# A fused language-model layer on one core: gathers that land in the residual's rows, and TensorE's loops written out

## The chip, the cores and the metric

The kernel runs on one core of one Trainium2 chip, in one launch. A core has TensorE (PE, with a separate row PEld for its weight loads), VectorE (DVE), ScalarE (ACT), GpSimd (POOL) and SyncE (SP), which here only issues transfers. The metric is the device time of one launch in microseconds (us), the median over runs. Lower is better.

## The reference

The input is 16 sequences of 128 token ids, a vocabulary of 8000 and a width of 256. In the order of the work:

```
h = base_weight.T[x] + (lora_A[x] @ lora_B)              # 256 + rank 16 columns per token
n = layernorm(h)
q, k, v, g = n @ Wq, n @ Wk, n @ Wv, n @ Wg              # 4 heads, dk 64, dv 128
gk = log_sigmoid(n @ gk_w1 @ gk_w2 + gk_b2) / 16         # gated linear attention, chunks of 64
o  = recurrence over the chunks (scores within one, a state between them)
h += (rms_norm(o) * g_norm_w * silu(g)) @ Wo
n2 = layernorm(h)                                        # 8 experts, each takes 16 positions of every sequence
h += (silu(n2 @ w1[e]) * (n2 @ w3[e])) @ w2[e]           # 256 -> 704 -> 256
```

Everything is float32. The kernel splits each operand of the large products in a high and a low part (`_hi`, `_lo`, of the type fp32r) and adds three products.

## The kernel before, in words

The order of the work is written out by hand, engine by engine, with semaphores between the engines.

**Opening and pairs.** The 16 sequences are taken in 8 pairs (`NP`). The table has 272 columns a row (`TW`): 256 of the embedding and 16 of the low rank. A gather fetches the 128 rows of one sequence, so each pair has two (`t` = 0 and 1); POOL issues them as indirect DMAs. An opening works on pair 0 alone. Then `step(i)`, for i from 0 to 7, works on four pairs at once: it embeds and normalizes pair i+1, projects pair i, does the output side of attention for pair i-1, and finishes pair i-2 (output projection, second residual, second norm, transposes). Each engine has its own `step`. On POOL a step is: the scale of the second norm (L435, L438), the scale of the first (L455, L458), the head scales `rr` (L443, L446), the gathers for pair i+2 (L416, L421), and the low part of a piece of the first expert's weights (`split_first`, L429). On PE it starts with the transposes of `xn` (L1177) and ends with those of `og` for t = 1 (L1123); in it are the output projection (L1041 to L1043 with `wo`), the scores (L1143), the transposes of the low-rank part of the next pair (`rank_of_next`, L1204), the low-rank product of this one (L1219, L1220), and the projections (L1041 to L1043). PE, DVE and ACT write out steps 0 to 2 and 7 and loop over 3 to 6 (`steps`); POOL loops over 3 to 5.

**Where gathered rows go.** The pair 0 goes into `open_G`, a part of the tile `og`. Every later pair goes into the one buffer `G`. POOL first copies the pair's two columns of ids to `ids_now` (L416) and waits until DVE has read the pair before out of `G` (`h_done`). DVE adds the low-rank product to `G` and writes the residual `Hres` (L901), 256 columns a row.

**Weights.** SP issues the attention weights in parts: q, k and the low rank first; V (L314, 512 KB) and G, the output gate (L315, 512 KB), when the gathers of pair 0 have landed; Wo when those of pair 1 have; then the first expert's (2.2 MB). ACT makes the high parts (L505), DVE the low ones (`wa_low`, L730; Wo in L944 to L948). In step 0 ACT converts V before it takes up the low-rank transposes of pair 1.

**Experts.** For each of the 8 experts and 6 chunks of 128 hidden columns, PE does `up` (L1041 to L1043) and two chunks later `down` (L1330 to L1333). ACT and POOL split the next expert's weights (L494 on POOL), DVE multiplies (L1011), splits the hidden values (L1019) and the down weights (L990). PE writes out experts 0 and 1 and loops over three pairs of experts.

Of the kernel before, what the change touches and what calls it, by code (L numbers as in the profile page):

```python
# [17 lines left out]
B, S, D = 16, 128, 256  # L18
VOCAB, RANK = 8000, 16
# [4 lines left out]
E, F = 8, 704  # L24
# [41 lines left out]
def layer_kernel(nc, ids, table, w_attn, w_o, low_rank, g_norm, w13, w2,  # L66
# [5 lines left out]
    with ctx:  # L72
# [29 lines left out]
        Hres = sb("Hres", [P, B, D])  # L102
        G = sb("G", [P, 2, TW])
# [19 lines left out]
        ids_now = sb("ids_now", [P, 2], i32)  # L123
# [19 lines left out]
        open_G = og[:, :, 0:TW]  # L143
# [21 lines left out]
        ids_sel, eps_set = sem("ids_sel"), sem("eps_set")  # L165
# [135 lines left out]
        def _(sp):  # L301
# [42 lines left out]
            def store_h2(j):  # L344
                sp.wait_ge(h2_done, j + 1)
                for t in range(2):
                    sp.dma_start(scratch[:, bass.ds(j, 1), t, :, :].rearrange("e o i d -> e (o i) d"),
                                 Hres[:, bass.ds(j * 2 + t, 1), :].rearrange("p o d -> p (o d)")).then_inc(h2_stored, 16)
# [40 lines left out]
        def _(pool):  # L389
# [17 lines left out]
            for t in range(2):  # L407
                nc.gpsimd.indirect_dma_start(
                    open_G[:, t, :], None, table,
                    bass.IndirectOffsetOnAxis(ap=ids_ok[:, t:t + 1], axis=0)).then_inc(open_gathered[t], 16)  # L410

            def gather(j):
                if on(j):
                    for t in range(2):
                        need(pool, gathered[t], 16 * (j - 1))
                    nc.gpsimd.tensor_copy(ids_now[:, :], ids_ok[:, bass.ds(j * 2, 2)]).then_inc(ids_sel, 1)  # L416
                    if not isinstance(j, int) or j > 1:
                        pool.wait_ge(h_done, j)
                    wait_apart(pool, ids_sel, j, pool_passed)
                    for t in range(2):  # L420
                        nc.gpsimd.indirect_dma_start(  # L421
                            G[:, t, :], None, table,
                            bass.IndirectOffsetOnAxis(ap=ids_now[:, t:t + 1], axis=0)).then_inc(gathered[t], 16)
# [24 lines left out]
            def step(i):  # L448
                if on(i - 2):
                    second_rstd(i - 2)  # L450
                if on(i + 1):
# [7 lines left out]
                    if not on(i - 1):  # L459
                        gather(j + 1)  # L460
                if on(i - 1):
# [3 lines left out]
                    if on(i + 1):  # L465
                        gather(i + 2)
# [3 lines left out]
            gather(1)  # L470

            for i in range(3):
                step(i)
            with pool.Fori(3, NP - 2) as i:
                step(i)
            for i in (NP - 2, NP - 1):
                step(i)
# [225 lines left out]
        def _(dve):  # L703
# [37 lines left out]
            def norm(src, j, stats, mv, bn_done, mv_done, rstd_done, xn_done):  # L741
                for t in range(2):
                    last = nc.vector.bn_stats(stats[:, t, :], src[:, bass.ds(2 * j + t, 1), :].rearrange("p o d -> p (o d)"))
# [8 lines left out]
            def normed(dst, src, j, mv, rstd, xn_done):  # L752
                for t in range(2):
                    last = nc.vector.tensor_scalar(  # L754
                        dst[:, t, :], src[:, bass.ds(2 * j + t, 1), :].rearrange("p o d -> p (o d)"),
# [51 lines left out]
            def second_residual(j):  # L807
                dve.wait_ge(wo_done, j + 1)
                rows = Hres[:, bass.ds(2 * j, 2), :]
# [25 lines left out]
            def open_h(t):  # L835
                dve.wait_ge(of(t, opening["lora"], lora_done), 1)
                dve.wait_ge(open_gathered[t], 16)
                nc.vector.tensor_tensor(Hres[:, t, :], open_G[:, t, 0:D], open_lora[t][:, t * D:(t + 1) * D],
                                        ALU.add).then_inc(of(t, opening["h"], h_done), 1)

            def one_bn(stats, t, row, ready, count, done):
                wait_apart(dve, ready, count, dve_passed)
                nc.vector.bn_stats(stats[:, t, :], Hres[:, row, :]).then_inc(done, 1)
# [5 lines left out]
            def one_normed(dst, t, row, mv, rstd, ready, count, done):  # L849
                dve.wait_ge(ready, count)  # L850
                nc.vector.tensor_scalar(dst[:, t, :], Hres[:, row, :], mv[:, t, 0:1], rstd[:, t:t + 1],
# [21 lines left out]
            def step(i):  # L873
# [22 lines left out]
                if on(en):  # L896
# [4 lines left out]
                    nc.vector.tensor_tensor(Hres[:, bass.ds(2 * j, 2), :], G[:, :, 0:D],  # L901
# [64 lines left out]
            def close_h2(t):  # L966
                dve.wait_ge(closing["wo"], t + 1)
                nc.vector.tensor_tensor(Hres[:, 2 * L + t, :], Hres[:, 2 * L + t, :], close_wo[t][:, t * D:(t + 1) * D],
# [431 lines left out]
```

## Time and profile before

| | |
|---|---|
| median of 3 runs | 271.16 us (270.92 to 272.79) |
| the profiled execution | 272.9 us, span 270.8 us |
| PE, PEld busy | 256.4 us (95%), 238.3 us (88%) |
| DVE, ACT, POOL busy | 213.0 us (79%), 175.2 us (65%), 113.1 us (42%) |
| granted TensorE clock | 1.000 over the span |
| DMA | 28.96 MB, mean 107 GB/s |

The span runs from the first instruction to the last; the time of an execution has some 2 us around it. PE is busy nearly throughout, and the span can be read along its row: from 0 to about 28 us the opening and step 0, then steps of 18.3 to 18.7 us to about 137 us, the last step and the closing to about 172 us, and the experts to 268 us.

### The profile page before, as it was taken

What the parts mean: (1) busy time and instruction counts of PE and PEld (TensorE: products, weight loads), DVE (VectorE), ACT (ScalarE), POOL (GpSimd) and SP (SyncE); (2) the same over time, 40 slices, a digit from 0 to 9 for tenths busy, and PEclk for the clock granted to TensorE, in tenths of its full rate; (3) what the DMA queues carried; (4) which work ended last, traced back from release to release, by engine and by line L of the source; (5) the groups of instructions that cost most, each with busy time, mean ns of one, the idle gap of its engine ahead of it and who ended that gap; (6) DMA issues with size and microseconds to landing.
All of it is one profiled execution on the core that took longest, in us unless ns stands there. A gap on an engine that the chain in (4) does not pass through costs nothing. (4 is left out here: it accounts for less than half of the span.)

```text
span 270.8 us, 6206 instructions
## 1 busy us (share of the span) xinstructions
PE 256.4 (95%) x1996; PEld 238.3 (88%) x1996; DVE 213.0 (79%) x458; ACT 175.2 (65%) x366; POOL 113.1 (42%) x143
## 2 busy tenths in 40 slices
PE   6569899999999999999999999999999999999994
PEld 6467788988979989889889789999999999999993
DVE  4647767887887778878876968489998989999963
ACT  4356757575875875676758731577786677768651
POOL 4403135145253453361511433276665765675500
PEclk9999999999999999999999999999999999999999
DMA  4558641102102102021001001694558393850211
GB/s 130 92 190 353 185 191 36 45 2 42 41 1 41 39 16 47 16 41 39 0 0 41 0 2 45 211 325 121 185 224 297 130 367 106 322 177 18 79 39 39
DMA packets 11522, 28.96 MB, mean 107 GB/s; under 512 B 1392, under 2 KB 6000, under 8 KB 11504
## 3 DMA queue, kind: packets, MB, share of 16 engines
q1 hardware_dynamic: 10736, 26.51, 28.4%
q0 software_dynamic: 768, 2.23, 4.8%
q8 instruction: 9, 0.15, 0.2%
q14 instruction: 9, 0.07, 0.1%
HBM read 24.54 MB, written 4.19 MB: 106 GB/s over the span
## 5 line engine op out<-in xcount | busy, mean ns | idle before, releaser
L494 POOL TENSOR_TENSOR e_lo<-raw,e_hi 128x512 fp32r<-128x512 f32 (+1 forms) x42 | 52.6, 1258 | 33.2 <-ACT e_hi L505 32.5
L1041 PE MATMUL bank<-x_hi,e_hi 128*128 (+1 forms) x176 | 49.2, 280 | 0.0
L1043 PE MATMUL bank<-x_hi,e_lo 128*128 (+1 forms) x176 | 48.9, 278 | 0.0
L1042 PE MATMUL bank<-x_lo,e_hi 128*128 (+1 forms) x176 | 48.9, 278 | 0.0
L505 ACT ACTIVATE e_hi<-raw 128x512 fp32r<-128x512 f32 (+2 forms) x96 | 46.9, 494 | 0.1
L505 ACT ACTIVATE o_hi<-og 128x256 fp32r<-128x256 f32 (+1 forms) x48 | 20.1, 419 | 23.3 <-DVE og L1011 23.1
L1041 PEld LDWEIGHTS bank<-x_hi,e_hi 128*128 128x128 f32 x176 | 33.1, 188 | 0.0
L1042 PEld LDWEIGHTS bank<-x_lo,e_hi 128*128 128x128 f32 x176 | 33.1, 188 | 0.0
L1043 PEld LDWEIGHTS bank<-x_hi,e_lo 128*128 128x128 f32 x176 | 33.0, 188 | 0.0
L1019 DVE TENSOR_TENSOR o_lo<-og,o_hi 128x256 fp32r<-128x256 f32 x40 | 28.7, 718 | 4.9 <-ACT o_hi L505 2.4
L990 DVE TENSOR_TENSOR e_lo<-raw,e_hi 128x256 fp32r<-128x256 f32 x42 | 32.3, 768 | 0.0
L1330 PE MATMUL bank<-e_hi,o_hi 128*128 128x256 f32 x96 | 27.4, 289 | 0.5 <-DVE o_hi L1019 0.5
L1041 PE MATMUL bank<-wa_hi,x_hi 128*128 128x512 f32 x64 | 26.6, 416 | 0.0
L1331 PE MATMUL bank<-e_lo,o_hi 128*128 128x256 f32 x96 | 26.5, 280 | 0.0
L1043 PE MATMUL bank<-wa_hi,x_lo 128*128 128x512 f32 x64 | 25.3, 395 | 0.0
L1042 PE MATMUL bank<-wa_lo,x_hi 128*128 128x512 f32 x64 | 25.2, 394 | 0.0
L1011 DVE TENSOR_TENSOR og<-am,bank 128x256 f32<-128x256 f32 (+1 forms) x48 | 19.9, 415 | 6.6 <-ACT am L683 5.8
L1333 PE MATMUL bank<-e_hi,o_lo 128*128 128x256 f32 x80 | 22.4, 280 | 0.0
L786 DVE SCALAR_TENSOR_TENSOR og<-bank,rr,sg 128x128 f32<-128x128 f32 x64 | 18.0, 344 | 4.2 <-POOL rr L446 3.4
L508 ACT ACT_TABLE_LOAD x16 | 20.5, 1283 | 1.1 <-PEq L1391 0.8
L505 ACT ACTIVATE lr_x<-bank 48x256 fp32r<-48x256 f32 (+2 forms) x17 | 5.4, 354 | 24.3 <-PE bank L1220 20.8
L683 ACT ACTIVATE am<-bank 128x256 f32<-128x256 f32 (+1 forms) x48 | 17.6, 367 | 4.9 <-PE bank L1043 4.6
(128 smaller groups left out, 695.8 us busy)
## 6 DMA issues: line engine op xcount, KB each, us to landing
raw<-w SPq DMA_DIRECT2D x16, 768.0 KB, 5.3
raw<-w SPq DMA_DIRECT2D x8, 640.0 KB, 5.5
scratch<-Hres SPq DMA_DIRECT2D x16, 128.0 KB
sg<-scratch SPq DMA_DIRECT2D x8, 256.0 KB, 4.8
out<-v_sb SPq DMA_DIRECT2D x8, 256.0 KB, 4.4
raw<-w_attn SPq DMA_DIRECT2D x2, 512.0 KB, 6.7
raw<-w_attn SPq DMA_DIRECT2D x1, 528.0 KB, 3.8
raw<-w_o SPq DMA_DIRECT2D x1, 512.0 KB, 4.1
```

The lines of the kernel that those rows point to most:

```text
L494: nc.gpsimd.tensor_tensor(e_lo[:, a:a + n], raw[1 - s][:, a:a + n], e_hi[:, a:a + n].bitcast(f32), ALU.subtract).then_inc(w13_lo_done, 1)
L505: return nc.scalar.activation(dst, src, ACT.Copy)
L508: act.add_instruction(mybir.InstLoadActFuncSet(name=nc.get_next_instruction_name(), engine=mybir.EngineType.Activation, act_func_set_id=n))
L990: nc.vector.tensor_tensor(e_lo[:, a:a + n], raw[1 - s][:, a:a + n], e_hi[:, a:a + n].bitcast(f32), ALU.subtract).then_inc(w2_lo_done, 1)
L1011: nc.vector.tensor_tensor(h32[0:r, w:w + ET], s_act[0:r, w:w + ET], up, ALU.mult).then_inc(mul_done, 1)
L1019: nc.vector.tensor_tensor(low, h32[0:r, w:w + ET], h_hi[0:r, w:w + ET].bitcast(f32), ALU.subtract).then_inc(hlo_done, 1)
L1041: mm(out, wh, xh, start=k == 0, stop=False)
L1042: mm(out, wh, xl, start=False, stop=False)
L1043: last = mm(out, wl, xh, start=False, stop=k == n - 1)
L1330: mm(y, h_hi[:, h], e_hi[:, a:a + D], start=c == 0, stop=False)
L1331: last = mm(y, h_hi[:, h], e_lo[:, a:a + D], start=False, stop=c == FC - 1)
L1333: last = mm(y, h_lo[:, h], e_hi[:, a:a + D], start=False, stop=False)
```

## The change

`G`, `open_G`, `ids_now` and the semaphore `ids_sel` go. `Hres` gets 272 columns a row, and every gather writes its pair's own rows of it, whose low-rank part lies behind the 256 columns. Every reader of `Hres` takes columns 0 to 256, DVE adds in place, and PE transposes columns 256 to 272. Since a pair has rows of its own, a gather waits neither for `h_done` nor for a copy of the indices. POOL issues the gathers of pairs 0 and 1 at once, and those of pair i+2 at the start of step i instead of near its end; in step 0 it first waits until the V and G weights have landed. POOL's and PE's steps are all written out, and PE's experts too. DVE, ACT and SP keep their loops.

```diff
-        Hres = sb("Hres", [P, B, D])
-        G = sb("G", [P, 2, TW])
+        Hres = sb("Hres", [P, B, TW])
...
-            def gather(j):
-                if on(j):
+            def gather(j):
+                if j > 1:
                     for t in range(2):
-                        need(pool, gathered[t], 16 * (j - 1))
-                    nc.gpsimd.tensor_copy(ids_now[:, :], ids_ok[:, bass.ds(j * 2, 2)]).then_inc(ids_sel, 1)
-                    if not isinstance(j, int) or j > 1:
-                        pool.wait_ge(h_done, j)
-                    wait_apart(pool, ids_sel, j, pool_passed)
-                    for t in range(2):
-                        nc.gpsimd.indirect_dma_start(
-                            G[:, t, :], None, table,
-                            bass.IndirectOffsetOnAxis(ap=ids_now[:, t:t + 1], axis=0)).then_inc(gathered[t], 16)
+                        pool.wait_ge(gathered[t], 16 * (j - 1))
+                for t in range(2):
+                    nc.gpsimd.indirect_dma_start(
+                        Hres[:, 2 * j + t, :], None, table,
+                        bass.IndirectOffsetOnAxis(ap=ids_ok[:, 2 * j + t:2 * j + t + 1], axis=0)).then_inc(
+                            of(j, open_gathered[t], gathered[t]), 16)
+
+            gather(0)
+            gather(1)
...
             def step(i):
+                if i == 0:
+
+                    pool.wait_ge(wa_v_in, 16)
+                    pool.wait_ge(wa_g_in, 16)
+                if i + 2 < NP:
+                    gather(i + 2)
                 if on(i - 2):
                     second_rstd(i - 2)
...
-                    nc.vector.tensor_tensor(Hres[:, bass.ds(2 * j, 2), :], G[:, :, 0:D],
+                    rows = Hres[:, bass.ds(2 * j, 2), 0:D]
+                    nc.vector.tensor_tensor(rows, rows,
                                             lora_ps[:, :].rearrange("p (t d) -> p t d", t=2), ALU.add).then_inc(h_done, 1)
...
-            steps(pe, step)
+            for i in range(NP):
+                step(i)
...
-            expert(0, 0, before=False)
-            expert(1, 1)
-            with pe.Fori(1, E // 2) as pair:
-                for s in range(2):
-                    expert(pair * 2 + s, s)
+            for e in range(E):
+                expert(e, e % 2, before=e > 0)
```

POOL's queue in the opening, up to the first norm of pair 1 (`veps`, `rstd`), before:

```order
L408 DMA og<-table,ids_ok 128x272 [waits ids_done,consts]
L408 DMA og<-table,ids_ok 128x272
L416 COPY ids_now<-ids_ok 128x2
L421 DMA G<-table,ids_now 128x272 [waits ids_sel]
L421 DMA G<-table,ids_now 128x272
L455 TENSOR_SCALAR veps<-mv 128x2 [waits rstd_done,mv_done]
L458 TENSOR_TENSOR rstd<-veps,minus_half 128x2 [waits xn_done,veps_done]
L416 COPY ids_now<-ids_ok 128x2 [waits gathered1,gathered0]
L421 DMA G<-table,ids_now 128x272 [waits h_done,ids_sel]
L421 DMA G<-table,ids_now 128x272
```

and in the change:

```order
L410 DMA Hres<-table,ids_ok 128x272 [waits ids_done,consts]
L410 DMA Hres<-table,ids_ok 128x272 x3
L410 DMA Hres<-table,ids_ok 128x272 [waits gathered0,gathered1,wa_g_in,wa_v_in]
L410 DMA Hres<-table,ids_ok 128x272
L454 TENSOR_SCALAR veps<-mv 128x2 [waits rstd_done,mv_done]
L457 TENSOR_TENSOR rstd<-veps,minus_half 128x2 [waits xn_done,veps_done]
```

The copy between the gathers of pairs 0 and 1 is gone, and the gathers of pair 2 stand before the norm of pair 1, behind the wait for the V and G weights.

POOL's queue from the head scales of step 2 on, before:

```order
L446 TENSOR_TENSOR rr<-ms,minus_half 128x4 [waits og_done,ms_done]
L416 COPY ids_now<-ids_ok 128x2 [waits gathered1,gathered0]
L421 DMA G<-table,ids_now 128x272 [waits h_done,ids_sel]
L421 DMA G<-table,ids_now 128x272
L429 TENSOR_TENSOR e_lo<-raw,e_hi 128x512 [waits w13_hi_done]
L474 UNCONDITIONAL_BRANCH
L474 ISA
L52 REGISTER_ALU [waits rstd2_done]
L435 TENSOR_SCALAR veps<-mv 128x2 [waits mv2_done]
```

and in the change:

```order
L439 TENSOR_TENSOR rr<-ms,minus_half 128x4 [waits og_done,ms_done]
L422 TENSOR_TENSOR e_lo<-raw,e_hi 128x512 [waits w13_hi_done]
L410 DMA Hres<-table,ids_ok 128x272 [waits gathered1,gathered0]
L410 DMA Hres<-table,ids_ok 128x272
L428 TENSOR_SCALAR veps<-mv 128x2 [waits rstd2_done,mv2_done]
```

The split of the expert's weights (`e_lo`) now follows the head scales at once, and the two gathers come behind it.

## Rows read from the trace of the kernel before

**Rows 1.** The page: engines; DMA queues; the chain that ended last, by engine.

```profile
PE 256.4 (95%) x1996; PEld 238.3 (88%) x1996; DVE 213.0 (79%) x458; ACT 175.2 (65%) x366; POOL 113.1 (42%) x143
...
q8 instruction: 9, 0.15, 0.2%
...
PE 37%; DVE 1%; issue 1%; ACT 0%; DVEq 0%
```

**Rows 2.** Waits of PE: engine, line, releaser, us in total, times, longest.

```profile
PE bank L1123 <- DVE og L786: 0.9, 5, 0.2
```

**Rows 3.** Timeline of PE, opening and step 1: start, us, instructions [idle before, releaser].

```profile
15.26 0.28 PE L1220 MATMUL bank<-x_lo,wr 128*48 128x256 f32 x1
17.43 0.38 PE L1204 MATMUL bank<-ident,G 128*16 128x128 f32 x2 [1.90 <-issue]
...
30.77 0.38 PE L1204 MATMUL bank<-ident,G 128*16 128x128 f32 x2 [0.69 <-issue]
```

**Rows 4.** Timeline of POOL, opening and step 0.

```profile
7.06 1.16 POOL L416 COPY ids_now<-ids_ok 128x2 int32<-128x2 int32 x1
...
10.31 0.95 POOL L421 DMA_INDIRECT G<-table,ids_now  x1 [0.30 <-issue]
23.67 0.19 POOL L455 TENSOR_SCALAR veps<-mv 128x2 f32<-128x2 f32 x1 [12.41 <-DVE mv L749]
```

**Rows 5.** Tile og up to 12 us, its two gathers: from issue to landing.

```profile
DMA to landing us min/median/max: 3.5/3.6/3.6
```

**Rows 6.** Tile G, its 14 gathers: from issue to landing.

```profile
DMA to landing us min/median/max: 3.3/3.7/7.0
```

**Rows 7.** Timeline of SP, opening: the issue of the V weights.

```profile
9.70 0.38 SPq L314 DMA_DIRECT2D raw<-w_attn  x1
```

**Rows 8.** Timeline of ACT, opening: high part of the V weights.

```profile
15.82 1.06 ACT L505 ACTIVATE wa_hi<-raw 128x1024 fp32r<-128x1024 f32 x1 [1.46 <-DMA raw<-w_attn]
```

**Rows 9.** Timeline of DVE, opening and the start of step 1.

```profile
6.96 1.22 DVE L730 TENSOR_TENSOR wa_lo<-raw,wa_hi 128x1024 fp32r<-128x1024 f32 x1
...
29.79 0.69 DVE L877 TENSOR_TENSOR x_lo<-bank,x_hi 128x512 fp32r<-128x512 f32 x1
```

**Rows 10.** Timeline of PE where steps 2, 3 and 5 begin.

```profile
44.33 0.38 PE L1177 MATMUL bank<-ident,xn 128*128 128x128 f32 x2
...
62.16 0.62 PE L1123 MATMUL bank<-ident,og 128*128 128x128 f32 x4
62.61 0.60 PE L1177 MATMUL bank<-ident,xn 128*128 128x128 f32 x4
...
99.33 0.61 PE L1123 MATMUL bank<-ident,og 128*128 128x128 f32 x4
99.89 0.65 PE L1177 MATMUL bank<-ident,xn 128*128 128x128 f32 x4
```

**Rows 11.** Line 938: duration ns min/median/max, first and last start us.

```profile
L938 DVE TENSOR_TENSOR e_lo<-raw,e_hi x6: 414/655/685, 65.1 to 154.0; - x4, 128x256 fp32r<-128x256 f32 x2
```

**Rows 12.** Timeline of POOL, step 4.

```profile
82.84 1.29 POOL L429 TENSOR_TENSOR e_lo<-raw,e_hi  x1
88.53 0.19 POOL L435 TENSOR_SCALAR veps<-mv 128x2 f32<-128x2 f32 x1 [4.40 <-DVE mv L749]
```

**Rows 13.** Timeline of DVE, step 4.

```profile
83.73 0.69 DVE L938 TENSOR_TENSOR e_lo<-raw,e_hi  x1
...
86.25 0.69 DVE L810 TENSOR_TENSOR Hres<-Hres,bank 128x512 f32 x1
```

**Rows 14.** Timeline of PE, step 4: last product of the output projection.

```profile
85.79 0.28 PE L1043 MATMUL bank<-wo_hi,o_lo 128*128 128x256 f32 x1
```

**Rows 15.** Timeline of PE, looped experts: a `down` after an `up`.

```profile
207.25 0.28 PE L1043 MATMUL bank<-x_hi,e_lo 128*128 x1
207.47 0.39 PE L1330 MATMUL bank<-e_hi,o_hi 128*128 128x256 f32 x1
```

**Rows 16.** Timeline of DVE, looped experts: the split before that `down`.

```profile
206.13 1.29 DVE L1019 TENSOR_TENSOR o_lo<-og,o_hi 128x256 fp32r<-128x256 f32 x1
```

More of the change, by code:

```diff
@@ L464, in step @@
                         head_scales(j, t)
-                    if on(i + 1):
-                        gather(i + 2)
                 if first_chunk(i):
                     split_first(i - 2)
[L470 to L476, printed above, removed]
+            for i in range(NP):
                 step(i)
@@ L742, in norm @@
                 for t in range(2):
-                    last = nc.vector.bn_stats(stats[:, t, :], src[:, bass.ds(2 * j + t, 1), :].rearrange("p o d -> p (o d)"))
+                    last = nc.vector.bn_stats(stats[:, t, :], src[:, bass.ds(2 * j + t, 1), 0:D].rearrange("p o d -> p (o d)"))
                 last.then_inc(bn_done, 1)
@@ L842, in one_bn @@
                 wait_apart(dve, ready, count, dve_passed)
-                nc.vector.bn_stats(stats[:, t, :], Hres[:, row, :]).then_inc(done, 1)
+                nc.vector.bn_stats(stats[:, t, :], Hres[:, row, 0:D]).then_inc(done, 1)
             def one_aggr(mv, stats, t, ready, count, done):
@@ L850, in one_normed @@
                 dve.wait_ge(ready, count)
-                nc.vector.tensor_scalar(dst[:, t, :], Hres[:, row, :], mv[:, t, 0:1], rstd[:, t:t + 1],
+                nc.vector.tensor_scalar(dst[:, t, :], Hres[:, row, 0:D], mv[:, t, 0:1], rstd[:, t:t + 1],
                                         ALU.subtract, ALU.mult).then_inc(done, 1)
@@ L900, in step @@
                         dve.wait_ge(gathered[t], 16 * j)
-                    nc.vector.tensor_tensor(Hres[:, bass.ds(2 * j, 2), :], G[:, :, 0:D],
+                    rows = Hres[:, bass.ds(2 * j, 2), 0:D]
+                    nc.vector.tensor_tensor(rows, rows,
                                             lora_ps[:, :].rearrange("p (t d) -> p t d", t=2), ALU.add).then_inc(h_done, 1)
@@ L1203, in rank_of_next @@
                     for t in range(2):
-                        last = nc.tensor.transpose(lr_ps[0:RANK, 0, t * S:(t + 1) * S], G[:, t, D:TW], ident[:, :])
+                        last = nc.tensor.transpose(lr_ps[0:RANK, 0, t * S:(t + 1) * S], Hres[:, bass.ds(2 * j + t, 1), D:TW].rearrange("p o r -> p (o r)"),
+                                                   ident[:, :])
                     return last
@@ L1270, in step @@
                         o_transpose(bk, 1)
-            steps(pe, step)
+            for i in range(NP):
+                step(i)
             L, M = NP - 1, NP - 2
```

21 lines of the change are left out of this document (6 added, 15 removed).

## The prediction

> **What bounds the kernel now.** I read the page first: PE is busy 95% of 270.8 us, and the chain that ended last is almost all PE [rows 1]. So an edit pays where it takes away a wait of PE or time between PE's instructions. The list of waits says which there are: five of at most 0.2 us at L1123, for DVE's `og`, make 0.9 [rows 2]; the largest sum stands at L1204, and the rest belongs to the start, the closing, or work that the edit leaves alone. A timeline of PE places the two waits at L1204: PE starts its last product of the low rank at 15.26, and the transposes of pair 1's gathered rows at 17.43, after 1.90 idle; the same transposes for pair 2 wait 0.69 before 30.77 [rows 3]. "Issue" there means that no engine's instruction released them. Line 1204 waits for `gathered`, so it is the gather. Then I followed that gather back (POOL, landings, SP), and forward (ACT, DVE), to see whether the time that comes free is taken by the next late thing. Last, I compared the written-out step 2 with the looped ones.
>
> **Opening, pair 1: -2.0 us.** Before, the copy of the ids starts at 7.06 and takes 1.16, and the second gather of pair 1 starts at 10.31 [rows 4]. With an issue of 0.95 and 0.30 between two, the gathers that now follow pair 0's directly start at about 7.3 and 8.6, so the second comes 1.7 us earlier. What it gains beyond that is its flight. The two of pair 0 landed 3.6 us after issue [rows 5]. Of those into `G` the slowest took 7.0 [rows 6]; 10.31 + 7.0 is 17.3, just ahead of PE's 17.43, so it is this one, and its packets ran beside the V weights, issued at 9.70 [rows 7]. Now 8.6 + 3.6 gives 12.2, and PE is there at 15.4 (15.26 and one spacing of 0.12). Even with 6.8 us of flight it would be in time. The wait goes: 17.43 - 15.4 = 2.0.
>
> What is late next? ACT converts V before it takes up PE's transposes: it waits for the load until 15.82 and is busy for 1.06 [rows 8]. If V lands when it did, ACT is free at 16.9, against some 15.8 that a shift by 2.0 needs, and about 1.1 us of the gain is lost again. I take it that V lands about a microsecond or more earlier, as its 512 KB no longer share the transfer engines with a gather. Then every engine moves by 2.0.
>
> POOL's new wait for V and G holds back the gathers of pair 2 and, behind them, the norm of pair 1. The gathers need 0.95 + 0.30 + 0.95 = 2.2 us after G lands. POOL had been idle for 12.4 us when the norm came at 23.67 [rows 4], and will be wanted at 21.7. So G may land as late as 19.4, 3.6 us after V did; it is as large and next in the same queue. No cost. Wo and the first expert's weights are issued when pair 1 has landed, at 12.2 instead of 17.3, but behind V and G in one queue, and nobody waits for them so early.
>
> **Step 1, pair 2: -0.4 us.** Its gathers went out behind POOL's norm at 23.67 [rows 4]; now they go at some 15 to 18, and even 7.0 us of flight end before PE's 28. But the 0.69 isn't all won: right behind these transposes PE needs `x_lo`, which DVE makes from 29.79 to 30.48 [rows 9], so PE goes on at 30.5 instead of 30.9.
>
> **Steps 3 to 6: -0.8 us.** Step 2 takes 62.61 - 44.33 = 18.28; the two after it 99.89 - 62.61 = 37.28, or 18.64 each [rows 10]. What differs is loop branches and DVE's chain to `og`. From the last transposes of `og` to the next step's first is 0.45 written out and 0.56 looped [rows 10]: 0.1 for PE's branch, which goes. In DVE's chain stands the split at L938: 414 ns at best, 655 in the middle [rows 11]. In step 4 it starts at 83.73, while POOL works on its own split, 82.84 to 84.13 [rows 12, 13]. Both read `raw` and `e_hi`. The change puts POOL's split ahead of the gathers, where it follows the head scales 3.3 us earlier (two issues, the copy and its wait), beside DVE work that reads PSUM. So L938 should take 0.41 and free 0.25. Of that DVE can use what PE leaves it: the second residual starts at 86.25 and PE's last product for it ends at 85.79 + 0.28 = 86.07 [rows 13, 14], so 0.14 after a hand-over of 0.04. With the branch, 0.24; I take 0.2, as PE's wait for `og` is no more than that [rows 2], in four steps. The bounds are nothing and the waits with the branches, 0.9 + 0.3 = 1.2. The gathers now end at about 83.4, and POOL's next job waits until 88.53 [rows 12], so they delay nobody.
>
> The trace thus shows two instructions on SBUF operands of DVE and POOL that slow one of them. By the Trainium skill (SBUF — State Buffer, Door section's practical consequences) a DVE instruction with two SBUF inputs contends with a GpSimd instruction that reads SBUF. By that rule, the four L938 are freed in full, 1.0 us, and an indirect gather is exposed too: those of pair 1 start while DVE works until 8.2, and would go out up to 0.9 us later, which the 3 us in hand still cover.
>
> **Experts: -0.1 us.** PE's three branches cost about 0.1 us each. But in each looped expert PE waits for DVE after an `up`: its last product starts at 207.25, the next at 207.47, where spacing is 0.12, and DVE's split before it took 1.29 us, from 206.13 to 207.42 [rows 15, 16]. DVE's and POOL's order there isn't touched, so most of the branch time turns into waiting. Bounds: nothing, and all that is lost at this place: 0.10 of delay and 0.11 by which that product lasts longer than the 0.28 of its neighbour, in six experts 1.2 us.
>
> **At nothing.** DVE's addition in place reads PSUM and SBUF as before; the row pitch changes no count of elements; the copies and POOL's branches lay in POOL's idle time.
>
> **Sum:** 2.0 + 0.4 + 0.8 + 0.1 = 3.3 us. The profiled execution's span goes from 270.8 to 267.5, its time of 272.9 to 269.6. That execution was 1.7 us above the median of 271.16, so the difference is carried over: 271.16 - 3.3 = **267.9 us**, -1.2%. One per cent, about what runs of this kernel can tell from no change, is 268.45.
>
> **Rivals.**
> - *The V weights are late next.* ACT's 15.82 stays, and 1.1 us of the opening goes back: 269.0. For it: V was issued at 9.70, which doesn't move. Against: it needed 6.1 us for 512 KB beside the gather. The same comes out if the fourth gather is caught by V's packets for over 7 us. 17%.
> - *The steps don't follow.* The gain of L938 falls into slack, or the gathers disturb DVE anew; 0.8 goes: 268.7. 10%.
> - *The experts follow PE.* If the branch's delay is what puts DVE late, the whole 1.2 goes: 266.8. 10%.
> - *Instruction fetch.* Written out, PE runs through three more steps and four more experts as new code: 3 x 18.6 + 4 x 12 = 104 us (12 us is an eighth of the experts' 96). The queue of instructions moved nine packets, 0.15 MB [rows 1], over some 167 us of other code, so five to six more would come, of about 1 us each (0.2% of 16 engines' span over nine). If each stalled PE in full, and a start-up with it, 6 to 7 us are added: 274, slower. It turns the sign once a fetch shows more than 3.3 / 6 = 0.55 us. Against: steps 0 to 2 and experts 0 and 1 are written out, and their spacing shows no such gap. 5%. By the Trainium skill (Runtime: NRT & Kernel Launch, Instruction fetch mechanics) fetch ahead is sequential and a taken branch out of its window is what stalls, so by that page unrolling can only win. The trace's branch cost is 0.1 us, little.
>
> The forecast has 58%, its own range 267.2 to 268.5. From 266.8 (experts) to 269.2 (V late, and somewhat more) the cases hold about 85%. Faster by over 1%: most of 58% and the experts' 10%, so 0.66. Within 1%: 0.29. Slower: 0.05.
>
> **What the new profile would show.** The wait at L1204's line near 15 gone, its transposes at 15.4, ACT's conversion of V at 14.4 to 14.8; at 15.8 still, rival one holds. The second such wait gone. L938's line at 0.41 in all six, and steps 3 to 6 at 18.3 to 18.45. At the expert boundaries the delayed `down` still there (gone, it would be rival three). Gaps of over 0.5 us in PE's row with no releaser, a step or expert apart, would be code fetch. The prediction fails if a gather of pair 1 lands after 15.4, or one of pairs 2 to 7 after PE asks for it.

## The result and the profile after

| | before | after |
|---|---|---|
| median, us | 272.54 (18 runs, 270.52 to 273.57) | 270.07 (18 runs, 269.8 to 271.86) |
| profiled execution, us | 272.9, span 270.8 | 270.2, span 268.4 |

The ratio is 0.9912, with a 95% interval of 0.9893 to 0.9931: a gain of 0.9%, which the forecast had put under "within 1%", with 0.29. The change gains 2.4 to 2.5 us where 3.3 were forecast, and its 270.07 lies 2.2 us above the forecast and above the range that ended at 269.2. Two things make up the 2.2. The median of before was 271.16 in the three runs that the forecast started from, and 272.54 in the eighteen that it was compared with: that is 1.4 us. The other 0.8 us is the gain of steps 3 to 6 and of the experts (0.9 in the sum), which didn't come: the traced span was to be 267.5 and is 268.4.

The traced execution of before isn't its typical one. The spans of those eighteen runs are not on record, but those of 48 further runs of before, made beside the experiments, are: 268.4 to 272.0, with a median of 269.8. The change has 268.35, and 268.1 to 268.6 in 17 of its 18 runs. So the traced span shrinks by 2.4 us, and that of the middle run by some 1.45. About 0.4 us more lie outside the span. The time of a run less its span is 2.1 in the middle run of before (2.04 to 2.97) and 1.7 to 1.8 in every run of the change; no row shows what that part is.

The head of the page after, which answers to [rows 1]:

```profile
span 268.4 us, 6042 instructions
PE 256.6 (96%) x1996; PEld 238.7 (89%) x1996; DVE 211.9 (79%) x458; ACT 175.2 (65%) x366; POOL 112.8 (42%) x136
...
q8 instruction: 16, 0.26, 0.4%
...
PE 45%; DVE 3%; ACT 1%; issue 1%; DVEq 0%; POOL 0%; POOLq 0%; ACTq 0%
```

PE's work is the same, its span shorter. The instruction queue moved 16 packets where it had moved 9. Next, the timeline of PE in the opening and in step 1, at the places of [rows 3] (columns as there):

```profile
15.29 0.27 PE L1211 MATMUL bank<-x_lo,wr 128*48 128x256 f32 x1
15.40 0.38 PE L1194 MATMUL bank<-ident,Hres 128*16 128x128 f32 x2
...
28.00 0.39 PE L1194 MATMUL bank<-ident,Hres 128*16 128x128 f32 x2
28.52 0.32 PE L1210 MATMUL bank<-x_hi,wr 128*48 128x256 f32 x1
```

Both waits for a gather are gone. Pair 1's transposes start at 15.40 instead of 17.43 and pair 2's at 28.00 instead of 30.77; after those PE waits for `x_lo` until 28.52, where before it went on at 30.91. The lead is therefore 2.03, then 2.4 us.

POOL in the opening, against [rows 4]:

```profile
6.14 0.95 POOL L410 DMA_INDIRECT Hres<-table,ids_ok  x1 [0.30 <-issue]
7.39 1.67 POOL L410 DMA_INDIRECT Hres<-table,ids_ok  x1 [0.30 <-issue]
9.37 0.95 POOL L410 DMA_INDIRECT Hres<-table,ids_ok  x1 [0.30 <-issue]
16.39 1.01 POOL L410 DMA_INDIRECT Hres<-table,ids_ok  x1 [6.08 <-DMA raw<-w_attn]
...
21.65 0.19 POOL L454 TENSOR_SCALAR veps<-mv 128x2 f32<-128x2 f32 x1 [3.00 <-issue]
```

Pair 1's gathers leave at 7.39 and 9.37. The wait for V and G ends before 16.39, and the norm of pair 1 at 21.65 comes on time behind pair 2's gathers. ACT's conversion of the V weights, in its timeline, against [rows 8]:

```profile
14.28 1.05 ACT L494 ACTIVATE wa_hi<-raw 128x1024 fp32r<-128x1024 f32 x1
15.82 0.64 ACT L494 ACTIVATE lr_x<-bank 16x256 fp32r<-16x256 f32 x2 [0.49 <-PE bank L1194]
```

It starts at 14.28 without a wait for the load, and ACT then waits 0.49 for PE: V is not late next. Steps 3 to 6 are another matter: together they take 74.40 us, and took 74.32. First come the busy times by engine in steps 2, 3 and 4, of before and then of after. The columns are stretch and length, then the busy time of PE, PEld, DVE, ACT and POOL with the number of instructions, PE's clock, the share of the transfer engines and GB/s.

```profile
44.33:62.61 18.28, 18.28 (x140) 16.52 (x139) 14.52 (x36) 12.93 (x23) 6.41 (x12) 1.00 0.14 31
62.61:81.30 18.69, 18.50 (x140) 16.44 (x139) 15.20 (x37) 13.08 (x23) 7.76 (x13) 1.00 0.14 31
81.30:99.89 18.59, 18.41 (x140) 16.50 (x139) 15.14 (x36) 12.98 (x23) 7.71 (x13) 1.00 0.15 29
```

```profile
41.88:60.23 18.35, 18.35 (x140) 16.57 (x139) 14.52 (x36) 12.94 (x23) 6.60 (x11) 1.00 0.15 31
60.23:78.98 18.75, 18.53 (x140) 16.62 (x139) 14.85 (x37) 13.04 (x23) 7.54 (x12) 1.00 0.14 31
78.98:97.54 18.56, 18.39 (x140) 16.57 (x139) 14.86 (x37) 12.99 (x23) 7.55 (x12) 1.00 0.14 30
```

DVE has 0.3 us less to do in each of steps 3 and 4, and the steps are as long as they were. Why, its rows in step 4 tell, with the group of line 928 from the list by lines (x6: busy us, mean ns) ahead of them:

```profile
L928 DVE TENSOR_TENSOR e_lo<-raw,e_hi (+1 forms) x6 | 2.5, 415 | 0.0
```

```profile
82.47 1.28 DVE L753 TENSOR_TENSOR am<-bank,mask 128x512 f32<-128x512 f32 x2
84.05 0.69 DVE L799 TENSOR_TENSOR Hres<-Hres,bank 128x512 f32 x1 [0.30 <-PE bank L1033]
...
92.62 1.13 DVE L775 SCALAR_TENSOR_TENSOR og<-bank,rr,sg 128x128 f32<-128x128 f32 x4 [0.52 <-POOL rr L439]
```

The split takes 0.41 us in all six places, as forecast ([rows 11] had 414 to 685 ns). What it frees turns into a wait of DVE for PE, of 0.30 us, ahead of the residual. PE's list of waits still holds the wait for `og`:

```profile
PE bank L1113 <- DVE og L775: 0.8, 4, 0.2
```

The experts take 95.21 us from PE's first product of them to its last, and took 95.22 before.

### The profile page after: what moved, and what is told of

The parts are those of the page before. It is cut to its first block, busy times and chain, and to the rows that moved or that the text cites. A ratio compares the mean times of both kernels' runs of the same rounds, so it can differ in the third digit from the quotient of the medians.

```text
span 268.4 us, 6042 instructions
## 1 busy us (share of the span) xinstructions
PE 256.6 (96%) x1996; PEld 238.7 (89%) x1996; DVE 211.9 (79%) x458; ACT 175.2 (65%) x366; POOL 112.8 (42%) x136
## 4 chain that ended last, share of the span: by engine, by line
PE 45%; DVE 3%; ACT 1%; issue 1%; DVEq 0%; POOL 0%; POOLq 0%; ACTq 0%
PE bank L1031 10%; PE bank L1032 10%; PE bank L1033 10%; PE bank L1322 5%; PE bank L1323 4%; PE bank L1325 3%; PE bank L1047 1%; DVE og L775 1%; PE bank L1113 1%; PE bank L1133 1%; PE bank L1084 1%; DVE ss L766 1%; DVE qg L810 0%; PE bank L1072 0%; ACT lsig L541 0%
## 5 line engine op out<-in xcount | busy, mean ns | idle before, releaser
L1031 PE MATMUL bank<-x_hi,e_hi 128*128 128x256 f32 x176 | 49.3, 280 | 0.0
L1032 PE MATMUL bank<-x_lo,e_hi 128*128 128x256 f32 x176 | 49.2, 279 | 0.0
L1033 PE MATMUL bank<-x_hi,e_lo 128*128 128x256 f32 x176 | 49.2, 279 | 0.0
L1009 DVE TENSOR_TENSOR o_lo<-og,o_hi 128x256 fp32r<-128x256 f32 x40 | 29.6, 739 | 5.0 <-ACT o_hi L494 2.9
L980 DVE TENSOR_TENSOR e_lo<-raw,e_hi 128x256 fp32r<-128x256 f32 x42 | 31.2, 743 | 0.0
L410 POOL DMA_INDIRECT Hres<-table,ids_ok x16 | 17.8, 1112 | 13.5 <-DMA raw<-w_attn 6.1
```

What stands on the lines that cost most here:

```text
L980: nc.vector.tensor_tensor(e_lo[:, a:a + n], raw[1 - s][:, a:a + n], e_hi[:, a:a + n].bitcast(f32), ALU.subtract).then_inc(w2_lo_done, 1)
L1009: nc.vector.tensor_tensor(low, h32[0:r, w:w + ET], h_hi[0:r, w:w + ET].bitcast(f32), ALU.subtract).then_inc(hlo_done, 1)
L1031: mm(out, wh, xh, start=k == 0, stop=False)
L1032: mm(out, wh, xl, start=False, stop=False)
L1033: last = mm(out, wl, xh, start=False, stop=k == n - 1)
```

## The experiments

Each run's ratio is taken to runs of the kernel before on the same chip; the interval is 95%. "Step 5", say, is the time between PE's first products of steps 5 and 6, and "the experts" is as above. In before, steps 4 to 6 take 18.58, 18.57 and 18.48; in after 18.56, 18.56 and 18.53. Step 3 is left out of the averages below. It is longer and varies more, 18.69 in before, 18.75 in after and 18.40 to 18.93 over all traces, and why was not tried.

**One part alone: pair 1's gathers without the copy.** The kernel before, with a few lines of `gather` changed; `G`, the loops and the other copies stay.

```diff
-                    nc.gpsimd.tensor_copy(ids_now[:, :], ids_ok[:, bass.ds(j * 2, 2)]).then_inc(ids_sel, 1)
+                    first = isinstance(j, int) and j == 1
+                    if not first:
+                        nc.gpsimd.tensor_copy(ids_now[:, :], ids_ok[:, bass.ds(j * 2, 2)]).then_inc(ids_sel, 1)
...
+                        at = ids_ok[:, 2 + t:3 + t] if first else ids_now[:, t:t + 1]
```

> The kernel before with one edit: pair 1's two gathers take their ids straight from the full tile, without the copy and its wait; everything else as before. Theory: the opening's gain is the second gather of pair 1 leaving its overlap with the V weights, 2.0 us, and it needs nothing else of the change. Span 270.8 - 2.0 = 268.8 us; the wait at PE's line for pair 1 gone, the 0.69 us wait for pair 2 still there, since its gathers still stand behind POOL's norm. Rival: the direct rows, the longer reach of the gathers or the written-out steps are needed too; then the span stays above 269.5 us.

Measured: 270.42 us (269.97 to 271.3), ratio 0.9945 [0.9923, 0.9966], span 268.2. Its waits of PE at the line of the gathers' transposes:

```profile
PE bank L1206 <- issue: 0.4, 1, 0.4
```

Pair 1's wait is gone (transposes at 15.29), pair 2's is 0.4 us instead of 0.69, and PE starts step 2 at 41.90, as in after. The experts take 95.16, and the spans of its five runs are 268.2 to 268.7, against 268.1 to 268.6 in after. This kernel still has the slow split (583 ns on average), and its steps 4 to 6 are 18.51, 18.55 and 18.46. So all that the change gains within the span comes from the copy between pair 0's and pair 1's gathers. The 0.35 us between the two medians isn't in the spans: two of the five runs have 2.7 us outside them. Pair 2's earlier gathers win nothing of their own. Here the gather lands at 28.25 and `x_lo` is done at 28.34, and PE goes on at 28.48; in after it goes on at 28.52.

**The same part undone.** The changed kernel, with the copy and the wait for it put back between the gathers of pairs 0 and 1.

```diff
             gather(0)
+            nc.gpsimd.tensor_copy(ids_now[:, :], ids_ok[:, 2:4]).then_inc(ids_sel, 1)
+            wait_apart(pool, ids_sel, 1, pool_passed)
             gather(1)
```

> The change with one thing put back: between the gathers of pair 0 and pair 1 POOL copies two columns of ids (to a tile that nobody reads) and waits for the copy, as the kernel before did. Theory: the copy either slips in ahead of DVE's split of the first attention weights (0.18 us; seen in the run with PE's loops written out) or is held until that ends (1.16 us; seen in the kernel before), and the second gather of pair 1 leaves at 9.7 or 10.3 us instead of 9.4. PE then waits 0.5 to 2.0 us for pair 1 again: span 268.9 to 270.4 us, and the single times spread over more than 1 us as those of the kernel before do, where the change's lie within 0.5. Rival: the copy is harmless and the direct rows or early queueing make the gain: 268.4 us.

Measured: 271.74 us (270.01 to 273.29), ratio 1.0016 [0.9987, 1.0045]. The spans are 268.3 to 271.6 with a median of 270.0, where before has 269.8 and the change 268.35: the gain is gone, and the spread of before is back. Its profiled execution, with a span of 269.2, is one of the shorter ones. The timeline of POOL and that of PE:

```profile
7.14 1.11 POOL L417 COPY ids_now<-ids_ok 128x2 int32<-128x2 int32 x1
9.08 0.98 POOL L411 DMA_INDIRECT Hres<-table,ids_ok  x1 [0.83 <-POOL ids_now L417]
10.37 0.95 POOL L411 DMA_INDIRECT Hres<-table,ids_ok  x1 [0.30 <-issue]
```

```profile
16.08 0.38 PE L1197 MATMUL bank<-ident,Hres 128*16 128x128 f32 x2 [0.59 <-issue]
```

The copy and the wait behind it put the last gather at 10.37, after the V weights are issued (9.47 here). Over the kernels, the traces show what a later start costs. V is issued at 9.39 to 9.70 in all of them.

| kernel | last gather of pair 1 starts | lands | PE's transposes | PE idle before them |
|---|---|---|---|---|
| the change | 9.37 | 14.40 | 15.40 | 0 |
| slow split, DVE out (below) | 9.46 | 15.44 | 15.54 | 0.11 |
| the change, PE's experts looped (below) | 9.61 | 15.57 | 15.66 | 0.17 |
| PE written out alone (below) | 9.72 | 15.83 | 15.92 | 0.52 |
| this one | 10.37 | 15.99 | 16.08 | 0.59 |
| before | 10.31 | 17.34 | 17.43 | 1.90 |

In the change and seven other traced kernels this gather starts at 9.13 to 9.37 and lands at 14.2 to 14.6, after 5.0 to 5.3 us, and PE doesn't meet it. In the five others of the table it needs 5.6 to 7.0 us. In the eight it starts before that kernel's V load is issued, in the five behind it, if only by 0.06 us (9.46 against 9.40). In the five, PE starts its transposes 0.09 to 0.10 us after the landing: the landing sets PE's start. Why one gather behind those loads lands after 5.6 us and another after 7.0 was not tried by itself.

The single times of this run lie 3.3 us apart, those of the changed kernel 0.5 us but for one of 18. That the copy brings the spread is shown. The landing is not all of it. Of 137 runs with a span and a clock on record nine have a span of 271.1 us or more, all of them of kernels with the copy, and all nine show a granted clock of 0.990 to 0.993; of the other runs four do. No such run is traced, so where the clock was at its lower level, and what PE did before, is not known. The 41 runs of before with a clock of 0.996 or more still span 268.4 to 270.4.

**PE written out, alone.** The kernel before with PE's steps and experts written out, nothing else.

```diff
-            steps(pe, step)
+            for i in range(NP):
+                step(i)
...
-            with pe.Fori(1, E // 2) as pair:
-                for s in range(2):
-                    expert(pair * 2 + s, s)
+            for e in range(E):
+                expert(e, e % 2, before=e > 0)
```

> The kernel before with PE's steps and experts written out and nothing else changed. Theory: the branches turn into waiting for DVE, in the steps and at the experts' boundaries: span 270.5 to 270.9 us. The forecast's step would give 0.4 to 0.5 us (0.1 a branch at seven branches, less what DVE holds): 270.4. Rival, PE's branches set the pace: 269.9 or less. Rival, fetch of more code stalls PE: above 271.5 us.

Measured: 271.53 us (270.51 to 273.21), ratio 0.9978 [0.9946, 1.001], span 269.2. Steps 4 to 6 take 18.58, 18.59 and 18.47 and the experts 95.17: no gain. The branch does go: the last transposes of `og` in step 4 are followed by the next step after 0.46 us instead of 0.55. But the first part of a step, up to the transposes of the gathered rows, takes 4.67 us on average of steps 4 to 6, and took 4.61. The shorter span has another source, the opening. Its timeline of POOL:

```profile
7.07 0.18 POOL L416 COPY ids_now<-ids_ok 128x2 int32<-128x2 int32 x1
8.07 1.35 POOL L421 DMA_INDIRECT G<-table,ids_now  x1 [0.81 <-POOL ids_now L416]
9.72 0.94 POOL L421 DMA_INDIRECT G<-table,ids_now  x1 [0.31 <-issue]
```

Here the copy got in ahead of DVE's split and took 0.18 us instead of 1.16 [rows 4], and PE's two waits at the gathers' transposes come to 1.2 us instead of 2.6. No line of GpSimd's program differs, so I take this for a variation that the kernel before has too, and no gain of the edit. The spans of its ten runs have a median of 269.45, and the interval of the ratio takes in 1.

**The experts of PE looped again,** in the changed kernel.

```diff
-            for e in range(E):
-                expert(e, e % 2, before=e > 0)
+            expert(0, 0, before=False)
+            expert(1, 1)
+            with pe.Fori(1, E // 2) as pair:
+                for s in range(2):
+                    expert(pair * 2 + s, s)
```

> The changed kernel with TensorE's experts 2 to 7 looped again. Theory: TensorE waits for VectorE in every expert, so three branches cost nothing: 95.2 us from the first expert product to the end, span 268.4 as with the change. Rival, the prediction's term: 0.1 us longer. Second rival: loops fetch less code, and the experts get shorter by a few tenths.

Measured: 270.07 us (269.82 to 270.25), ratio 0.9927 [0.991, 0.9945], span 268.5, experts 95.13 (95.21 in after). Writing them out on PE alone is worth nothing. In its opening, whose code is that of the change, DVE's split of the first weights ends 0.25 us later (8.49), pair 1's last gather leaves at 9.61, and PE waits for it (the table above). So the change has its last gather out only just in time.

**Gathers of pairs 3 to 7 behind the head scales again,** ahead of POOL's split, in the changed kernel. It was to bring back the slow split on DVE.

```diff
-                if i + 2 < NP:
-                    gather(i + 2)
+                if i == 0:
+                    gather(2)
...
+                if i > 0 and i + 2 < NP:
+                    gather(i + 2)
```

> The change with the gathers of pairs 3 to 7 back at their old place, after the head scales and ahead of POOL's split of the expert's weights (so the split is 2.5 us later and again beside DVE's split of the down weights). Theory now: DVE's split takes 0.65 us again, but DVE's slack before the second residual takes it, because PE's output projection ends there at the same time; span 268.4 us as the change, within 0.2. The forecast's theory: the four contended splits cost 0.14 to 0.25 us each, span 269.0 to 269.4 us.

Measured: 269.94 us (269.85 to 270.7), ratio 0.9928 [0.9907, 0.995], span 268.1, steps as in after. The group of the split, line 930 here:

```profile
L930 DVE TENSOR_TENSOR e_lo<-raw,e_hi (+1 forms) x6 | 2.5, 414 | 0.0
```

It stayed at 414 ns. Without the copy and its wait POOL's split still comes early enough (79.63 to 80.94 in step 4) to miss DVE's at 81.33. So the run shows that the place of the gathers costs nothing, and doesn't test the contention.

**DVE's steps written out,** in the changed kernel.

```diff
-            steps(dve, step)
+            for i in range(NP):
+                step(i)
```

> The change with DVE's steps written out too (its experts stay looped). Theory now: in the looped steps DVE's second residual starts 0.14 us late, since a register instruction of 94 ns stands between the wait for PE's output projection and the instruction, and the two norms behind it have 0.1 us each of the same kind; the chain from there to og is what PE waits for at the end of each step. Four steps lose 0.15 to 0.3 us each: span 267.3 to 267.8 us. Rival, PE's own work (its spacing of 0.117 us in the output projection) sets the step: 268.2 to 268.4 us.

Measured: 269.41 us (269.29 to 269.62), ratio 0.9902 [0.9886, 0.9919], span 267.6. Steps 4 to 6 take 18.40, 18.41 and 18.36, 0.16 us less than in after. DVE's timeline at the residual of step 4, and PE's wait for `og`:

```profile
83.53 0.69 DVE L799 TENSOR_TENSOR Hres<-Hres,bank 128x512 f32<-128x512 f32 x1 [0.16 <-PE bank L1034]
```

```profile
PE bank L1114 <- DVE og L775: 0.4, 2, 0.2
```

PE's last product of the output projection starts at 83.21 here and ends at 83.49, and DVE's residual starts 0.04 us after it. In after the product ends at 83.86 and the residual starts at 84.05, 0.18 later. Between them, in the trace's rows of register instructions, DVE runs one of 94 ns, which computes the loop's address and carries the wait for the product. It can't run ahead of that wait, so it stands on the path. In before it stands there too: the product ends at 86.07, this instruction starts at 86.11, the residual at 86.25. Over steps 4 to 6 the residual starts 0.35 us after PE's transposes of the gathered rows in each of the four traced kernels with DVE looped that the table below lists, whether the split is slow or fast, and 0.20 to 0.25 in the three with DVE written out.

**Both of the last two together.**

```diff
-            steps(dve, step)
+            for i in range(NP):
+                step(i)
...
-                if i + 2 < NP:
-                    gather(i + 2)
+                if i == 0:
+                    gather(2)
```

> DVE's steps written out as in the run above, and the gathers of pairs 3 to 7 back ahead of POOL's split, so that DVE's split of the down weights is held again (0.65 instead of 0.41 us). Theory: there DVE waits only 0.16 us for PE's output projection instead of 0.30, and PE no longer waits for og, so the 0.24 us is no longer covered in full: about 0.1 us in each of four steps, span 267.8 to 268.1 us against 267.6. Rival, the contention never reaches PE: 267.6.

Measured: 269.53 us (269.4 to 269.58), ratio 0.9921 [0.9885, 0.9957], span 267.7. The split again took 416 ns, so this too is a run without the contention, and equal to the one before.

**The contention with DVE written out.** The next two start from the first experiment's kernel, which has the slow split by its copies of the ids. DVE's steps are written out; the second has PE's steps and experts written out as well.

```diff
-            steps(dve, step)
+            for i in range(NP):
+                step(i)
```

> The kernel before with pair 1's gathers taking their ids directly, and VectorE's steps written out; TensorE and GpSimd keep their loops, and GpSimd's copy of the ids for pairs 3 to 7 and its place behind the head scales stay, so VectorE's split should again run beside GpSimd's (0.65 us, not 0.41). With VectorE looped, that split at 0.41 or 0.65 made no difference to a step (18.57 and 18.55 us for step 5). Theory: what stands behind TensorE's last product of the output projection is VectorE's register instruction, and the split only matters once it uses up VectorE's 0.16 us of waiting ahead of the residual: steps 4 and 5 at 18.40 + 0.24 - 0.16 = 18.5 us, span 267.8. Rival: the split's contention is never on the path: 18.40, span 267.5. Second rival: it costs its whole 0.24 as the prediction's term had it: 18.65 us, span 268.3.

> The same with TensorE's steps and experts written out too. It tells what TensorE's own form is worth once VectorE's register instruction is gone. A looped step takes 4.61 us from its start to the transposes of the gathered rows and loses 0.06 at the branch; a written-out one 4.70 and nothing. Theory: these cancel, steps within 0.05 us of the run with TensorE looped, experts 95.2 us. Rival, the prediction's: 0.06 to 0.1 us a step and 0.1 over the experts come off, span 0.4 us shorter than with TensorE looped.

Measured: with PE looped 269.91 us (269.45 to 271.06), ratio 0.9932 [0.9909, 0.9954], span 267.7; with PE written out 269.63 (269.32 to 270.02), ratio 0.9918 [0.99, 0.9937], span 267.6. The group of the split in the first, and its residual in step 4:

```profile
L940 DVE TENSOR_TENSOR e_lo<-raw,e_hi 128x256 fp32r<-128x256 f32 x6 | 3.5, 579 | 0.0
```

```profile
82.47 1.27 DVE L766 TENSOR_TENSOR am<-bank,mask 128x512 f32<-128x512 f32 x2
83.67 0.67 DVE L812 TENSOR_TENSOR Hres<-Hres,bank 128x512 f32<-128x512 f32 x1
```

The split is slow. Its 0.26 us use up DVE's wait: no time in brackets at the residual, where there were 0.16 us. Steps 4 to 6 take 18.39, 18.53 and 18.34 with PE looped, 18.43, 18.41 and 18.39 with PE written out. The averages of 18.42 and 18.41 stand next to 18.39 with the fast split, where the expectation had 18.5.

These averages hide something, which shows when a step is cut at the transposes of the gathered rows. Up to there PE works on the output projection and the queue of its products alone sets the pace: in some stretches they start every 113 ns, in others every 118, and both occur in one kernel (the three first parts of the run with PE looped are 4.60, 4.70 and 4.65). The rest of the step holds PE's waits for DVE and the branch. From the starts of PE's products, averages of steps 4 to 6, us:

| kernel | split on DVE | DVE's steps | PE's steps | first part | rest | step |
|---|---|---|---|---|---|---|
| before | slow | looped | looped | 4.61 | 13.93 | 18.54 |
| pair 1's gathers alone | slow | looped | looped | 4.58 | 13.93 | 18.51 |
| PE written out alone | slow | looped | written out | 4.67 | 13.88 | 18.54 |
| the change | fast | looped | written out | 4.70 | 13.85 | 18.55 |
| slow split, DVE out | slow | written out | looped | 4.65 | 13.77 | 18.42 |
| slow split, both out | slow | written out | written out | 4.67 | 13.74 | 18.41 |
| the change, DVE out | fast | written out | written out | 4.70 | 13.69 | 18.39 |

In the rest each of the three has its own price, much the same in each pair of rows: the loop of DVE 0.14 to 0.16, the loop of PE 0.03 to 0.05, the slow split 0.03 to 0.05. The change takes the last two away, 0.08 us a step, and the first part gives 0.09 back. Each row is one traced execution, so these hundredths rest on their agreement between rows.

**POOL's wait for V and G left out,** in the changed kernel.

```diff
                 if i == 0:
-
-                    pool.wait_ge(wa_v_in, 16)
-                    pool.wait_ge(wa_g_in, 16)
```

> The change without POOL's wait for the V and G weights ahead of pair 2's gathers. They then leave when pair 1's have landed, at 14.4 instead of 16.4 us, beside the end of G's transfer. Theory: V has landed by then (13.8), G has 1.5 us in hand before ACT takes it up at 17.1: span 268.4 us as the change, the wait neither costs nor brings anything. Rival, packets of a gather beside a weight load delay both by microseconds: G after 17.1 and the span up to 269.5 us.

Measured: 269.74 us (269.6 to 270.78), ratio 0.9925 [0.989, 0.9959], span 268.0. Pair 2's first gather leaves at 15.01, by its timeline. The interval doesn't tell this kernel from after. Its spans have a median of 268.05 against 268.35; in the traced executions 0.19 of that is step 3, 18.56 instead of 18.75, and the cause was not looked for. So leaving the wait out does no harm; whether the wait costs 0.3 us is open.

**Everything written out:** DVE's and ACT's steps, and the experts of DVE, ACT and POOL, on top of the change.

```diff
-            with pool.Fori(0, E // 2 - 1) as pair:
-                for s in range(2):
-                    expert(pair * 2 + s, s)
-            expert(E - 2, 0)
+            for e in range(E - 1):
+                expert(e, e % 2)
...
-            steps(act, step)
+            for i in range(NP):
+                step(i)
...
-            with dve.Fori(1, E // 2 - 1) as pair:
-                for s in range(2):
-                    expert(pair * 2 + s, s)
+            for e in range(2, E - 2):
+                expert(e, e % 2)
```

> Everything written out: the change with DVE's and ACT's steps and DVE's, ACT's and POOL's experts without loops (SP keeps its own). Theory: the steps stay where DVE's alone put them, 18.40 us, or lose some hundredths more; in the experts register instructions leave DVE's and ACT's chain before the down product that PE waits for, 0.05 to 0.1 us at each of six boundaries. Span 267.0 to 267.5 us. Rival, the delay at the experts' boundaries is DVE being held by POOL's split, untouched by loops: 267.6. Rival, more code to fetch on three engines: above 268.

Measured: 268.86 us (268.61 to 270.41), ratio 0.9901 [0.9877, 0.9925], span 266.9, the best median of all. The experts take 94.77 us instead of 95.21, which no edit of PE alone had moved, and the steps are those of the run with DVE written out. It is 1.2 us below the changed kernel. The two intervals overlap, and the spans tell the kernels apart: 266.9 to 267.3 in eight of nine runs, against 268.1 to 268.6 in 17 of 18. Which of the three engines' experts gives the 0.4 was not tried apart.

## Why the prediction was wrong, and where it held

**Opening and step 1: these terms hold, for the traced execution.** Forecast were 2.0 and 0.4; the lead is 2.03 when pair 1's rows are transposed and 2.4 after pair 2's. The transposes start at 15.40 (forecast 15.4), and ACT's conversion at 14.28, a little ahead of the forecast window. One detail was off: the fourth gather leaves at 9.37, not 8.6, since the third took 1.67 instead of 0.95, and it lands at 14.4 after 5.0 us, not at 12.2. The second experiment and the first show the mechanism from both sides: copy in, gain gone; copy out alone, all of it there.

The third gather is late because of DVE. It starts at 7.39, in the middle of DVE's split of the weights (7.02 to 8.24), and takes 0.72 us more than its neighbours. In all eleven traces without the long copy in between, wherever the split ends (8.01 to 8.56), this issue ends 0.81 to 0.86 us after it; the long copies, in before and in the kernel with the copy put back, end 0.04 us after it. By the Trainium skill (SBUF — State Buffer, Who interferes with whom) a DVE instruction with two SBUF inputs contends with a GpSimd instruction that reads SBUF, and for the copy the trace agrees (1.16 us instead of 0.18). For a DMA that GpSimd issues the same section says that a `tensor_tensor` did not hold it up, by an inference on the ports; the 1.67 us against 0.95 show otherwise, and the measurement decides.

The 0.9 us that the forecast allowed for this covered it here, but the slack behind it was smaller than stated. The forecast had 3 us in hand from a flight of 3.6; the flight was 5.0, and the gather landed 1.0 us ahead of PE. With the split 0.25 us later it landed at 15.57, after the 15.4 that the forecast named as its sign of failure.

**Steps 3 to 6: the step that failed.** 0.8 us were forecast and none came. Two terms were too large, and one was missing. The term of the split was 0.14 us a step. It came from the residual's start at 86.25 against PE's end at 86.07, less 0.04 for the hand-over. The split did fall to 0.41 us in all six places. But those 0.14 belonged to DVE's register instruction, which waits for PE like the residual itself; with DVE written out they go, with the fast split alone they don't. The split's own worth is 0.03 to 0.05. The term of the branch was 0.1 and is 0.03 to 0.05. What was missing is the first part of the step (up to the transposes of the gathered rows), where PE's products start every 118 ns throughout after the change and mostly every 113 before: 4.70 against 4.61 us. So 0.2 forecast for a step is 0.08 gained and 0.09 given back. The rival "the steps don't follow" had this outcome, with 10%, and one of its paths is part of it: what the split freed fell into DVE's wait. The longer first part it didn't have.

**Experts: 0.1 forecast, none measured.** 95.22 before, 95.21 after, and 95.13 with PE looped again. The delayed `down` is still there, at 205.14 behind 204.87 in the timeline of after (0.27, where 0.12 is the spacing). Rival three is out as to PE's branches. That other engines' loops hold 0.4 us, the last experiment shows.

**Code fetch: no cost.** The queue of instructions moved 7 packets more, and no gap of PE answers to them: the experts have before's length, and steps 3 to 6 together within 0.1 us. By the Trainium skill (Runtime: NRT & Kernel Launch, Instruction fetch mechanics) fetch ahead in straight code is hidden; the trace agrees, and shows 0.03 to 0.05 us a step gained by the missing branches, which is no stall for code.

**The base: the second step that failed.** The forecast took the median of three runs, saw that the profiled execution lay 1.7 us above it, and carried that difference over, as if it had nothing to do with the wait that the edit removes. The three runs were low: the eighteen have a median of 272.54 and the 48 beside the experiments one of 272.02. But the profiled execution was also a long one, by 1.0 us in its span (270.8 against a median of 269.8), so its wait of 1.90 us is no typical one. The opening's 2.4 us are right for the traced execution only; in the middle run the span shrank by 1.45. That the median nevertheless moved by 2.47 is in part luck: some 0.4 us came from outside the span, which the forecast had left as it was. The rows could have told: a landing of 3.3 to 7.0 us ahead of a wait of PE ([rows 3, 6]) is a wait whose length changes from run to run. Runs of before lie 3 us and more apart, so a base from three of them was known to a microsecond at best, and the range of 2.4 us had no part for that.

## What to carry to other kernels

Where an instruction of a looped engine seems to start at another engine's end, a register instruction that the timeline leaves out may stand between them; ahead of pricing a faster instruction there, subtract the hand-over that a looped engine needs (0.18 us here; 0.04 written out). When a small gain doesn't show in the sum, cut the stretch where the kinds of waits change and compare the parts over several kernels, as two effects of 0.08 us can cancel in every step. And where the wait that an edit removes depends on a landing that varies, the profiled execution is one draw of it: take the base and the usual span from many runs, price the wait against those, and put their spread into the range.

## What the runs showed of the hardware

- A copy of 128x2 on GpSimd took 1.11 to 1.16 us where DVE's split with two SBUF inputs was under way, ending 0.04 us after it, and 0.18 where it got in ahead of it. An indirect gather's issue that met that split took 1.35 to 1.92 us, ending 0.81 to 0.86 us after it, and 0.95 elsewhere.
- A loop's register instruction of 94 to 100 ns, behind a wait, delayed DVE's addition: it starts 0.18 to 0.19 us after PE's last product with it, and 0.04 without it where DVE is free. PE's loop cost 0.03 to 0.05 us a step.
- PE's products of 128x256 in the output projection start every 113 or every 118 ns, for stretches of eight and more, with the same shapes and no wait shown between them. Steps 2 to 6 of the change have 118 throughout; before has mostly 113. Written-out code alone is not the reason: with PE written out in before's program, the first parts of steps 4 to 6 are 4.69, 4.70 and 4.61 us, and looped, with DVE written out, 4.60, 4.70 and 4.65. What decides it stays open.
- Pair 0's second gather landed 3.2 to 3.6 us after its issue. Pair 1's last one took 5.0 to 5.3 us where it started ahead of the first load of 512 KB, and 5.6 to 7.0 where it started behind that load's issue. Kernels in which PE meets the later ones have single times that lie some 3 us apart, with a granted clock of 0.990 to 0.993 in the longest runs.
